# Attention by pairs of heads, the output projection inside its last steps, the second norm back to back, and silu on ScalarE

**Profile.** The page is one execution under the profiler, slowest core; times in us unless marked ns, Lnnn a source line. Parts: engine busy times, 40 slices in busy tenths (PEclk is TensorE's granted clock), DMA queues, the critical chain, the costliest instruction groups (busy, mean ns, idle before and its releaser), DMA issues.

```text
span 834.1 us, 12897 instructions
## 1 busy us (share of the span) xinstructions
PE 799.3 (96%) x3993; PEld 690.5 (83%) x3994; DVE 594.9 (71%) x967; ACT 442.4 (53%) x684; POOL 179.8 (22%) x221
## 2 busy tenths in 40 slices
PE   4999999889999989799999999999999999999998
PEld 3987999889999977579998878777777778877886
DVE  7857644547767765688453884999999996699458
ACT  4432433346556563142342764788788874687340
POOL 4555545400000041004201020111111220011133
PEclk9999999969999999999999999999999999999999
DMA  6643334751211223144954894999999998699137
GB/s 237 205 128 103 126 127 153 267 189 51 77 51 53 75 84 119 51 152 125 378 175 139 289 404 158 346 401 392 398 391 398 394 397 327 193 378 384 77 119 284
DMA packets 52118, 183.34 MB, mean 220 GB/s; under 512 B 8092, under 2 KB 8364, under 8 KB 51908
## 3 DMA queue, kind: packets, MB, share of 16 engines
q1 hardware_dynamic: 41364, 146.52, 48.3%
q0 software_dynamic: 10720, 36.38, 11.7%
HBM read 168.60 MB, written 20.03 MB: 226 GB/s over the span
## 4 chain that ended last, share of the span: by engine, by line
PE 88%; DVE 4%; DMA 4%; ACT 2%; issue 1%; POOL 0%; SPq 0%; ACTq 0%; DVEq 0%
PE bank L1087 28%; PE bank L1088 27%; PE bank L1089 27%; DMA raw<-weights 3%; PE bank L1248 2%; PE bank L1188 2%; DVE ring_tail L718 1%; PE bank L1288 1%; PE bank L1094 1%; DMA res<-x 1%; ACT prob L574 1%; ACT ring_tail L509 1%; ACT ring L509 0%; DVE ring L718 0%; DVE probT L718 0%
## 5 line engine op out<-in xcount | busy, mean ns | idle before, releaser
L718 DVE TENSOR_TENSOR ring<-raw_more,ring 128x1024 fp32r<-128x1024 f32 x132 | 152.8, 1219 | 7.8 <-ACT ring L658 7.8
L1087 PE MATMUL bank<-ring,xgT 128*128 128x512 f32 x320 | 131.3, 410 | 0.0
L658 ACT ACTIVATE ring<-raw_more 128x1024 fp32r<-128x1024 f32 x124 | 124.7, 1060 | 5.4 <-PE bank L1089 5.1
L1088 PE MATMUL bank<-ring,xgT 128*128 128x512 f32 x320 | 126.6, 396 | 0.0
L1089 PE MATMUL bank<-ring,xgT 128*128 128x512 f32 x320 | 126.3, 395 | 0.0
L1087 PE MATMUL bank<-ring,ring_tail 128*128 128x384 f32 x352 | 121.4, 345 | 0.5 <-DVE dup_junk L798 0.3
L1088 PE MATMUL bank<-ring,ring_tail 128*128 128x384 f32 x352 | 119.2, 339 | 0.0
L1089 PE MATMUL bank<-ring,ring_tail 128*128 128x384 f32 x352 | 119.1, 338 | 0.0
L718 DVE TENSOR_TENSOR ring<-raw,ring 128x1024 fp32r<-128x1024 f32 x80 | 94.6, 1221 | 5.2 <-ACT ring L509 3.7
L718 DVE TENSOR_TENSOR ring_tail<-raw,ring_tail 128x1024 fp32r<-128x1024 f32 x56 | 72.9, 1308 | 34.6 <-ACT ring_tail L509 34.4
L509 ACT ACTIVATE ring_tail<-raw 128x1024 fp32r<-128x1024 f32 x56 | 58.5, 1053 | 39.5 <-PE bank L1089 27.0
(11 more groups left out here) (211 smaller groups left out, 1485.0 us busy)
## 6 DMA issues: line engine op xcount, KB each, us to landing
raw<-weights SPq DMA_DIRECT2D x140, 512.0 KB, 5.2
raw_more<-weights SPq DMA_DIRECT2D x132, 512.0 KB, 5.7
y_dram<-y_sb POOLq DMA_DIRECT2D x20, 512.0 KB, 6.4
y_dram<-x POOLq DMA_DIRECT2D x11, 512.0 KB, 10.3
res<-x SPq DMA_DIRECT2D x3, 512.0 KB, 4.0
xn_dram<-rows POOLq DMA_DIRECT2D x3, 512.0 KB, 2.9
out<-res SPq DMA_DIRECT2D x6, 256.0 KB, 4.6
mask_dram<-edge_w,edge_at POOLq DMA_INDIRECT x48, 3.0
```

What stands on the lines that cost most here:

```text
L658: a.activation(hi(dst + k), raw_of(r), ACT.Copy).then_inc(hi_done, 1)
L718: return v.tensor_tensor(dst, src, f32(high), ALU.subtract)
L1087: mm(ps, l_hi, r_hi, start=start, stop=False)
L1088: mm(ps, l_hi, r_lo, start=False, stop=False)
```

**Starting point.**

| what | value |
|---|---|
| time, median of 3 (lowest, highest) | 833.25 us (832.62, 834.16) |
| the profiled execution: its own time, its span | 835.68 us, 834.1 us |
| PE, DVE, ACT, POOL busy, share of the span | 96%, 71%, 53%, 22% |
| mean granted clock of PE | 0.988 |
| granted clock of PE at 350 to 355 us, 355 to 360 us | 0.56, 0.76 |
| first and last exponential of attention start at | 174.7, 306.7 us |
| last low part of the attention output (DVE) begins at | 320.78 us |
| matmul of the output projection, 128x512, start to start | 0.23 us |
| PE's wait for the last rows of the second norm | 4.56 us |
| PE's waits for POOL's low parts | 2.8 us in 2 waits |
| DVE, one low part of a piece 128x1024 | 1.22 us |
| DMA, whole span | 183.34 MB, mean 220 GB/s |

**Reference program.**

```python
x = x + gnn(layernorm(x))          # x: 384 x 1024, fp32
x = x + ffn(layernorm(x))

# gnn: double projections, masked attention with 16 heads of 64
q = x @ wq.T + bq; k = x @ wk.T + bk; v = x @ wv.T + bv
q2 = (q @ wiq.T + biq).reshape(N, H, D).transpose(1, 0, 2)     # k2, v2 alike
scores = jnp.einsum('hnd,hmd->hnm', q2, k2) * scale + mask[None]
attn = jax.nn.softmax(scores, axis=-1)
out = jnp.einsum('hnm,hmd->hnd', attn, v2).transpose(1, 0, 2).reshape(N, 1024)
return out @ wo.T + bo

# ffn: 16 experts of inner width 512, top 4 of 2 groups of 4, one shared expert of 1024
cw = routing weights from sigmoid(x @ gate_w.T)
act = silu(x @ Wg[e].T) * (x @ Wu[e].T)
y = sum over chosen e of cw[e] * (act @ Wd[e].T)
return x + y + silu(x @ Ws_g.T) * (x @ Ws_u.T) @ Ws_d.T
```

**Change tried.**

- Attention goes by pairs of heads. The scores of one third of the rows are made for both heads at once: the six matmuls alternate between the head in rows 0 to 63 and the head in rows 64 to 127, into two banks. PE's list has four places per pair for a half projection. The probabilities of odd pairs lie in the tile of the rows.
- The turned probabilities go through two banks instead of three.
- In the last pair and the step behind it the four places hold chunks of the output projection (35 of the 48 chunks). DVE writes all low parts of its weights, POOL none.
- The second norm of the first two thirds of the rows runs back to back on DVE, the third behind two evictions; the additions of rows to the residual come later.
- The 11 fills of y_dram are spread over attention.
- ACT computes silu itself; the multiplication by the sigmoid on DVE falls away, in the shared expert and in each block.

Cut to its core:

```diff
-        prob = sb("prob", [P, 2, T, NODES], F32, attn)
+        prob_even = sb("prob_even", [P, 2, T, NODES], F32, attn)
...
+        PAIRS = HEADS // 2
+        prob_odd = rows[:].rearrange("p t f -> p (t f)")[:, 0:2 * T * NODES].rearrange("p (h t n) -> p h t n", h=2, t=T)
+
+        def prob(p, x, t):
+            return (prob_odd if p % 2 else prob_even)[:, x, t, :]
+
+        def score_bank(t, x):
+            return bank[(0, 2, 0)[t] + x * (1, 3, 1)[t]]
+
+        def turned_bank(h, m):
+            return bank[3 + (3 * h + m) % 2]
...
-            return bank[n if n < 2 * T else 6 + n % 2]
+            return bank[n if n < 2 * T else (6, 7, 0, 1, 2, 3)[n - 2 * T]]
 
         def wo_bank(t, half):
-            return 2 * t + half if t or half else 6
+            return ((6, 1), (2, 0), (5, 3))[t][half]
...
+                pool.wait_ge(out_lo, (j - EXPERTS) // 2 + 1)
                 pool.dma_start(y_dram[j], x[0:P, :]).then_inc(y_fill, 16)
-
-
-            pool.wait_ge(lo_done, P_O + 4)
-            for p in range(P_O + 4, P_O + C):
-                pool.wait_ge(hi_done, p + 1)
-                g.tensor_tensor(lo(p), raw_of(raw_index(p)[0]), f32(hi(p)), ALU.subtract).then_inc(lo_done, 1)
...
-                a.activation(sig[:], bank[o % 2][:, 0:NODES], ACT.Sigmoid).then_inc(sig_s, 1)
+                    act.wait_ge(silu_s, o)
+                a.activation(sig[:], bank[o % 2][:, 0:NODES], ACT.Silu).then_inc(sig_s, 1)
...
-                a.activation(act_s[:, half, :], bank[half][:, 0:256], ACT.Sigmoid).then_inc(sig_done, 1)
+                a.activation(act_s[:, half, :], bank[half][:, 0:256], ACT.Silu).then_inc(sig_done, 1)
...
+            for p in range(PAIRS + 1):
+                ready, new, ahead = p > 0, p < PAIRS, p < PAIRS - 1
+                was = 2 * p - 2
+                if ready:
+                    probT_split(was, 0)
+                    probT_split(was, 1)
+                if p > 1:
+                    out_split(was - 1)
+                if new:
+                    masked(p, 0, 0)
+                    masked(p, 0, 1)
+                    masked(p, 1, 0)
+                else:
+                    split(P_O + 6)
+                    split(P_O + 7)
+                if ready:
+                    probT_split(was, 2)
+                if new:
+                    masked(p, 1, 1)
+                    masked(p, 2, 0)
+                    masked(p, 2, 1)
+                if ahead:
+                    pair_split(PAIR0 + 2 * p + 2)
+                if new:
+                    split(P_IQK + 2 * p + 4)
+                if new and not ahead:
+                    split(P_O + 3)
+                if new:
+                    normalise(p, 0)
+                if ready:
+                    probT_split(was + 1, 0)
+                    probT_split(was + 1, 1)
+                    out_split(was)
+                    probT_split(was + 1, 2)
+                if new:
+                    normalise(p, 1)
+                if ahead:
+                    split(P_IQK + 2 * p + 5)
+                    pair_split(PAIR0 + 2 * p + 3)
+                elif new:
+                    split(P_O + 4)
+                    split(P_O + 5)
+            out_split(HEADS - 1)
...
             second_norm(0)
-            add_rows(0)
+            second_norm(1)
             xT_split(2 * T, xn2T)
             xT_split(2 * T + 1, xn2T)
-            second_norm(1)
-            add_rows(1)
-            xT_split(2 * T + 2, xn2T)
-            xT_split(2 * T + 3, xn2T)
             second_norm(2)
-            xT_split(2 * T + 4, xn2T)
-            xT_split(2 * T + 5, xn2T)
-            add_rows(2)
-            for p in range(P_GU + 2, P_GU + GU_AHEAD):
+            for n in range(2 * T + 2, 4 * T):
+                xT_split(n, xn2T)
+            for p in range(P_GU + 2, P_GU + 4):
                 split(p)
+            for t in range(T):
+                add_rows(t)
+            for p in range(P_GU + 4, P_GU + GU_AHEAD):
+                split(p)
...
-                v.tensor_tensor(sig[:], bank[o % 2][:, 0:NODES], sig[:], ALU.mult).then_inc(silu_s, 1)
-                dve.wait_ge(silu_s, 2 * o + 1)
...
-                v.tensor_tensor(act_s[:, half, :], bank[half][:, 0:256], act_s[:, half, :],
-                                ALU.mult).then_inc(mul_done, 1)
-                dve.wait_ge(mul_done, 2 * j + half + 1)
...
+            def scores(p, t):
+
+                n = slice(t * P, (t + 1) * P)
+                q = [qk2[64 * x:64 * x + 64, p % 2, 0] for x in range(2)]
+                k = [qk2[64 * x:64 * x + 64, p % 2, 1] for x in range(2)]
+                for i, (l, r) in enumerate(((0, 0), (0, 1), (1, 0))):
+                    for x in range(2):
+                        ins = mm(score_bank(t, x)[:, 0:NODES], q[x][:, l, n], k[x][:, r, :], start=(i == 0), stop=(i == 2))
+                        if i == 2:
+                            ins.then_inc(s_done, 1)
...
+            def between(p, part):
+
+                if p < PAIRS - 1:
+                    m = 2 * p + 2 + part // 2
+                    if part % 2 == 0:
+                        pe.wait_ge(proj_lo, PAIR0 + m)
+                        pe.wait_ge(lo_done, P_IQK + m + 1)
+                    pair_part(m, range(4 * (part % 2), 4 * (part % 2) + 4))
+                elif (p, part) == (PAIRS - 1, 0):
+                    pe.wait_ge(proj_lo, PAIR0 + HEADS)
+                    wo_ready(1)
+                    wo_part(0, 0, range(0, 2))
+                elif (p, part) == (PAIRS - 1, 1):
+                    pe.wait_ge(sm_done, 3 * HEADS - 2)
+                    wo_part(1, 0, range(0, 2))
+                    wo_part(2, 0, range(0, 2))
+                elif (p, part) == (PAIRS - 1, 2):
+                    wo_ready(3)
+                    wo_part(0, 0, range(2, 4))
+                    wo_part(1, 0, range(2, 4))
+                elif (p, part) == (PAIRS - 1, 3):
+                    wo_part(2, 0, range(2, 4))
+                    pe.wait_ge(sm_done, 3 * HEADS)
+                    wo_part(0, 1, range(0, 4))
+                    wo_part(1, 1, range(0, 4))
+                elif part == 0:
+                    wo_ready(5)
+                    wo_part(0, 0, range(4, 6))
+                    wo_part(1, 0, range(4, 6))
+                elif part == 1:
+                    wo_part(2, 0, range(4, 6))
+                    wo_part(0, 1, range(4, 6))
+                elif part == 2:
+                    wo_part(1, 1, range(4, 6))
+                    wo_ready(6)
+                    wo_part(0, 0, range(6, 7))
+                else:
+                    for t, half in ((0, 1), (1, 0), (1, 1), (2, 0)):
+                        wo_part(t, half, range(6, 7))
+
+            def wo_ready(c):
+
+                pe.wait_ge(lo_done, P_O + c + 1)
+                pe.wait_ge(out_lo, 2 * c + 2)
...
-            for h in range(HEADS + 1):
-                if h == HEADS:
-                    pe.wait_ge(out_lo, HEADS - 2)
-                    wo_part(0, 0, range(C - 2, C - 1))
-                    pe.wait_ge(sm_done, 3 * HEADS)
-                    wo_part(0, 1, range(C - 1))
-                if h:
-                    pe.wait_ge(p_done, 3 * h)
-                    for m in range(T):
-                        for t in range(T):
-                            ins = nc.tensor.transpose(bank[3 + m][:, t * P:(t + 1) * P],
-                                                      prob[:, (h - 1) % 2, t, m * P:(m + 1) * P], ident[:])
-                        ins.then_inc(pT_done, 1)
-                if h < HEADS:
-                    pe.wait_ge(proj_lo, PAIR0 + 2 * (h // 2) + 2)
-                    r = slice(64 * (h % 2), 64 * (h % 2) + 64)
-                    q, k = qk2[r, h // 2 % 2, 0], qk2[r, h // 2 % 2, 1]
-                    for t in range(T):
-                        n = slice(t * P, (t + 1) * P)
-                        mm3(bank[t][:, 0:NODES], q[:, 0, n], q[:, 1, n], k[:, 0, :], k[:, 1, :], True,
-                            True).then_inc(s_done, 1)
-                if h < HEADS - 2:
-                    pair_project(h + 2)
-                elif h < HEADS:
-
-                    if h == HEADS - 2:
-                        pe.wait_ge(proj_lo, PAIR0 + HEADS)
-                    wo_part(0, 0, range(0, C - 4) if h == HEADS - 2 else range(C - 4, C - 2))
-                if h:
-                    c = slice((h - 1) // 2 * P, (h - 1) // 2 * P + P)
-                    if h > 1:
-                        pe.wait_ge(out_lo, h - 1)
-                    for m in range(T):
-                        pe.wait_ge(pT_lo, 3 * (h - 1) + m + 1)
-                        ins = mm3(bank[7][:, 0:NODES], v2[:, 0, m, c], v2[:, 1, m, c], probT[:, 0, m, :],
-                                  probT[:, 1, m, :], m == 0, m == T - 1)
-                    ins.then_inc(pv_done, 1)
+            for p in range(PAIRS + 1):
+                ready, new = p > 0, p < PAIRS
+                was = 2 * p - 2
+                if ready:
```

(207 more changed lines are left out.)

14 lines of the change are left out of this document (1 added, 13 removed).

**Predicted.** The prediction took TensorE to set the time before and during attention, VectorE behind the last head, and TensorE with full DMA in the experts. Its terms, 8 + 1.5 - 1 + 1 = 9.5 us less, gave 823.5 us, range 816 to 832 us.

**Outcome.** The edit saved 2.6% of the run time.

The changed kernel took 812.14 us (median of 4 runs, 812.04 to 812.62), against 833.7 us of the kernel before in the same comparison: the ratio is 0.974, 95% interval 0.9721 to 0.9759. The profiled spans are 810.5 us and 834.1 us, 23.6 us apart.

What follows compares the result with a forecast made beforehand.

Steps and rivals of the forecast that it cites:

- scores of two heads side by side: Attention's 144 score matmuls, about 25 us: pairing heads on both array halves saves 9 us, less 1 us of new waits.
- the output projection and norm moved: Attention's last steps and second norm: 6 us of idle time filled, 10 us given back behind the last head, about 1.5 us won.
- 1 us for the clock: Behind attention: TensorE idles longer, so its clock may stay low for longer afterwards, about 1 us lost.
- silu on ACT: Experts: dropping VectorE's multiplications by the sigmoid was counted as 1 us saved.
- 1 us of waits: Attention: new waits, as VectorE's some 13 us of work per pair must fit in about 15.7 us instead of 16.8.
- bound by weight loads: Attention's scores: nine turnings with their loads take 1.15 us, 0.13 us each; at that distance 7 us are saved.
- full overlap: Attention's scores: matmuls on the two array halves overlapping completely would save 12.5 us.
- alternating between the two halves: Attention's scores: with matmuls alternating between halves of the array, two can run side by side.
- only TensorE's steady state bounds attention: Before and during attention: TensorE, busy 20.00 of 20 us, sets the time; only less work or idling there moves the end.
- the dropped multiplications lie on VectorE, beside the path: Experts: TensorE is busy 99.14 of 100 us and DMA full, so dropping VectorE's multiplications counts 1 us.
- The norm's chain: Behind the last head: VectorE's three thirds of the second norm, with evictions and two splits ahead, take about 19.5 us.
- idle time that the moved chunks would fill: Attention's last steps: 21 more output projection chunks, 14.4 us, fill about 6 us of TensorE's idle time.

**Why the time fell by more than was forecast.**

The prediction was 823.5 us, from four terms: scores of two heads side by side, 8 us net; the output projection and norm moved, 1.5 us less 1 us for the clock; silu on ACT, 1 us. Measured were 812.14 us. The direction was right and the size was not. (From 833.25 us, the four terms give 823.75.)

The main cause of the outcome is that score matmuls on rows 0 to 63 and on rows 64 to 127 run side by side. With both heads' scores put on the same 64 rows, a pair of heads took 17.45 us instead of 15.91, and before 17.45 us: 8 pairs at 1.54 us make 12.3 us, over half of the 23.6 us between the profiled spans. In the last pair 1.2 us of it are lost again to a wait for VectorE, so some 11 us reach the router. The prediction took 9 us less 1 us of waits, between a bound by weight loads (0.13 us per matmul) and full overlap (12.5 us). In the steady state it was full overlap. The bound came from the pace of nine turnings of probabilities, each with its load, and did not hold for the two halves: twelve score matmuls with their loads took 1.24 us, 0.10 us each. The Trainium skill, page "TensorEngine Tiling (Array Packing)", section "Tiling Modes", states that different tiles can execute weight loads and matmuls in parallel. This case's trace agrees, with 12 matmuls in 1.24 us against 2.31 us on one half. The words "alternating between the two halves" were too narrow: with three matmuls of each head in a row the kernel took 811.4 us, no longer than with them alternating. The prediction also read a pair of the kernel before as 16.8 us, where the trace has 17.45.

The step that failed outright was that only TensorE's steady state bounds attention, read from 20 of 20 us busy. At its start ACT waited 3.62 and 6.23 us for weights whose transfers ran beside 11 fills of 512 KB, PE idled 3.03 and 2.02 us, and the granted clock was 0.63, 0.69 and 0.50 of full in 165 to 170, 170 to 175 and 180 to 185 us. The prediction had no term for this. Spreading the fills alone, in the kernel before, brought 7.7 us (828.33 against 835.99 us, interval 4.1 to 9.5 us) and moved the router's start by 8.4 us; moving only the two weight splits behind the first exponentials brought 5.4 us. With the new order the fills cost nothing: put back in a burst they left 812.1 us. About 8 us of the gain are this stall. Its waits are 3.7 us of it, since 1.3 of the 3.03 us stay with the fills spread, and the rest goes with matmuls that started 0.32 us apart instead of 0.17, at the lower of the two levels, 1.2 GHz. The Trainium skill, page "TensorE: Matmul & The Clock Gate", section "HAM oscillation — how this bites in real kernels", describes a kernel that waits for transfers between short stretches of matmuls and starts each stretch at the low clock. This case's trace agrees for the wait of 3.03 us, behind which the matmuls started 0.32 us apart from the second on; behind that of 2.02 us the clock was still 0.99 in 175 to 180 us and fell to 0.50 in 180 to 185 us.

The second step that failed was "the dropped multiplications lie on VectorE, beside the path". They stood in the chain from the gate's matmul to the down projection, ahead of two splits of 2.35 us and the low half of the turned activations. In 12 of 20 blocks PE waited for the end of that chain. With sigmoid and multiplication put back the kernel took 817.25 us, 5.1 us more than 812.14, and PE lost 0.43 us in each of those 12 blocks, about the length of one DVE instruction (0.42 us). A PE busy for 99.14 of 100 us hid it, as a matmul is listed with 0.40 us while the next starts 0.23 us later, so its record covers a gap of up to 0.17 us.

The norm's chain was sized well: three thirds with two evictions and two splits ahead took 19.1 us from the last low part's end (314.17 to 333.29 us), 19.5 were forecast. TensorE idled longer for the norm's rows (7.6 us instead of 4.56) and the clock stayed low, as forecast; that this cost the forecast 1 us isn't seen, as the stretch from the router to the first block was 0.4 us shorter than before. What was mis-sized is the idle time that the moved chunks would fill. The prediction took about 6 us; PE's waits in those last steps were 4.8 us before, 2.8 of them for POOL's low parts, and 3.0 us after, so on balance 1.8 us were filled.

The sum of the three shown causes in the spans of the profiles is 12.3 + 8.4 + 5.2 = 25.9 us, 2.3 us more than the spans differ. So the moved projection, the norm and the new waits together cost about 2.3 us, where 0.5 us of cost was forecast (1.5 - 1 - 1). Three new waits of PE for DVE show: 1.3 and 0.7 us for queries and keys at the start of attention, and 1.6 us for a maximum of the last pair. That these parts cost something follows by subtraction only; no run had them alone.

**What to carry to other kernels.**

A busy share near 100% doesn't say that an engine is never late: lay the starts of the same instructions side by side, or look for starts further apart than the slot. Read the start of a stage by itself, since a stall there can cost its own length and then matmuls at the lower clock (here 3.7 of about 8 us were waits); what stands ahead of a stage's first result in an in-order list should not wait for a transfer. When matmuls contract over 64 rows, put work for both halves next to each other in TensorE's list (here twelve took 1.24 us instead of 2.31). And when a variant changes values that steer the program, compare a stretch ahead of the branch and not the end time.

**What the runs showed of the hardware.**

Two groups of matmuls on different halves of the array overlapped even when three of one half stood in a row: twelve took 1.28 us to the next start, close to the alternating order (1.24 us) and unlike one half (2.31 us). Their starts came in six twos, 0.01 us apart within a two and mostly 0.17 us from one two to the next. Which of the two heads' matmuls each record belongs to isn't shown, so how TensorE orders them is open. The Trainium skill, page "TensorE: Matmul & The Clock Gate", section "The mechanism", states that matmuls start and end strictly in the order of the program. One after the other at 0.17 us within a half, with a start of the other half never ahead of the one before it in the list, twelve in groups of three would need eight such steps from the first start to the last, 1.4 us, and another 0.2 to the next start, 1.6 us in all; that is an estimate. The measurement, 1.01 us from the first start to the last and 1.28 us to the next, is below it, so this case's trace doesn't agree with strict order.
